# Nine picked fields instead of twelve in the third tile of an embedding kernel

### What does this kernel compute?

```python
B, M0, D = (256, 39, 16)          # the batch is 1024 here
e = jnp.stack([tbl_0[ids[:, 0]], ..., tbl_38[ids[:, 38]]], axis=1)
def _cin(inputs, weights):        # X0 = Xi = inputs
    for W in weights:             # 39*39 -> 128, then 39*128 -> 128
        z = jnp.einsum('bmd,bnd->bdmn', X0, Xi).reshape(..., M0 * mi)
        Xi = jnp.einsum('bdp,po->bod', z, W)
        res.append(Xi)
    return jnp.sum(jnp.concatenate(res, axis=1), axis=-1)
h = jnp.concatenate([z, dense_ctx], axis=1)
h = jnp.maximum(h @ W_top1 + b_top1, 0.0)
h = jnp.maximum(h @ W_top2 + b_top2, 0.0)
y = h @ W_top3
```

### What does the change do?

The third tile (t = 2) looks up nine fields by picks, in three picks, and gathers the other thirty. `HOT`, the largest count from the third tile on, follows: it goes from 12 to 9, and with it the size of four buffers, the array of ids that is broadcast to them, and how many of the 18 small tables lie in `hot_tables` or in `rest_tables`.

```diff
-LOOKED_UP = [18, 18, 12, 6, 6, 6, 6, 6]
+LOOKED_UP = [18, 18, 9, 6, 6, 6, 6, 6]
 PICKED_FIRST, PICKED_NEXT = 2, 2
 HOT = max(LOOKED_UP[2:])
```

### What did one profiled run look like?

One profiled execution on the slowest core, in us unless ns is written; L12 is line 12 of the kernel. 1 busy time (PEld: TensorE's weight loads), 2 busy tenths in 40 slices (PEclk: granted clock), 3 DMA queues, 4 the chain that ended last, 5 costly groups with the idle time before them and its releaser, 6 DMA issues.

```text
span 434.1 us, 9987 instructions
## 1 busy us (share of the span) xinstructions
PE 400.7 (92%) x4156; PEld 386.8 (89%) x4156; DVE 233.0 (54%) x389; ACT 138.8 (32%) x254; POOL 239.9 (55%) x238
## 2 busy tenths in 40 slices
PE   0717999998999999999999999999999999999987
PEld 0617999998999999999999999999999999999976
DVE  0767978669345744547354844556453834534111
ACT  3151035422523243333423223334333232322321
POOL 6777778777777777777777777777600000000000
PEclk9977899999999999999999999999999999999999
DMA  5864897874355316540454215540453024330000
GB/s 166 241 146 116 213 226 199 219 229 128 97 150 168 94 21 183 179 126 8 121 163 145 84 46 182 161 119 8 138 181 118 18 72 159 116 100 2 0 2 2
DMA packets 42699, 52.57 MB, mean 121 GB/s; under 512 B 9426, under 2 KB 22526, under 8 KB 42399
## 3 DMA queue, kind: packets, MB, share of 16 engines
q1 hardware_dynamic: 34361, 48.73, 36.9%
q0 software_dynamic: 7488, 1.93, 4.1%
q10 hardware_dynamic: 806, 1.28, 1.2%
HBM read 13.56 MB, written 0.00 MB: 31 GB/s over the span
## 4 chain that ended last, share of the span: by engine, by line
PE 76%; DMA 7%; POOL 5%; issue 4%; DVE 3%; SPq 3%; ACT 2%; DVEq 0%
PE acc L704 38%; PE top_ps L752 14%; PE wide L735 7%; POOL rows_sb L372 5%; DMA a_sb<-s_sb 4%; PE wide L683 4%; PE top_ps L776 3%; SPq L277 3%; PE xg_ps L752 2%; PE xg_ps L717 2%; DMA b_sb<-s_sb 2%; PE wide L820 2%; PE top_ps L767 1%; PE top_ps L766 1%; DVE z_sb L472 1%
## 5 line engine op out<-in xcount | busy, mean ns | idle before, releaser
L372 POOL DMA_INDIRECT rows_sb<-in_tbl,ids_sb x234 | 239.7, 1024 | 73.2 <-issue 71.0
L704 PE MATMUL acc<-w_sb,z_sb 117*128 117x128 f32 (+1 forms) x1792 | 232.8, 278 | 2.9 <-DVE z_sb L472 2.7
L704 PEld LDWEIGHTS acc<-w_sb,z_sb 117*128 117x128 f32 (+1 forms) x1792 | 215.1, 193 | 6.7 <-issue 4.7
L472 DVE TENSOR_TENSOR z_sb<-b_sb,a_sb 117x512 f32<-117x512 f32 x192 | 129.9, 695 | 97.0 <-PE acc L704 86.8
L604 ACT COPY g_sb<-wide 128x320 f32<-128x320 f32 x124 | 74.5, 752 | 63.8 <-PE wide L735 59.3
L752 PE MATMUL top_ps<-g_sb,w_sb 128*128 128x128 f32 x546 | 72.2, 275 | 0.0
L752 PEld LDWEIGHTS top_ps<-g_sb,w_sb 128*128 128x128 f32 x546 | 66.5, 192 | 0.0
L597 ACT COPY x1g_sb<-acc 128x512 f32<-128x512 f32 x32 | 18.8, 586 | 96.7 <-PE acc L704 80.2
L472 DVE TENSOR_TENSOR z_sb<-s_sb,a_sb 78x512 f32<-78x512 f32 x32 | 22.0, 689 | 34.4 <-DMA a_sb<-s_sb 19.2
L735 PE MATMUL wide<-xd_sb,x1g_sb 32*128 32x80 f32 x1024 | 36.4, 278 | 3.7 <-ACT x1g_sb L597 2.0
L735 PEld LDWEIGHTS wide<-xd_sb,x1g_sb 32*128 32x128 f32 x1024 | 31.7, 186 | 8.3 <-ACT x1g_sb L597 3.8
(11 more groups left out here) (85 smaller groups left out, 209.2 us busy)
## 6 DMA issues: line engine op xcount, KB each, us to landing
b_sb<-s_sb SPq DMA_DIRECT2D x95, 234.0 KB
a_sb<-s_sb SPq DMA_DIRECT2D x179, 78.0 KB
rows_sb<-in_tbl,ids_sb POOLq DMA_INDIRECT x234
small_ids_sb<-in_small_ids SPq DMA_DIRECT2D x2, 1152.0 KB
hot_ids_sb<-in_hot_ids SPq DMA_DIRECT2D x5, 384.0 KB
w_sb<-in_w SPq DMA_DIRECT2D x2, 640.0 KB
wt_sb<-in_wt SPq DMA_DIRECT2D x2, 512.0 KB
a_sb<-s_sb ACTq DMA_DIRECT2D x13, 78.0 KB
```

What stands on the lines that cost most here:

```text
L372: nc.gpsimd.indirect_dma_start(rows_sb[:, u, f * DIM:(f + 1) * DIM], None, tables[f], bass.IndirectOffsetOnAxis(ap=ids_sb[:, t, f:f + 1], ...
L472: nc.vector.tensor_tensor(z_sb[0:rows, slot, :], shifted, a_sb[0:rows, q % 2, n, :], ALU.mult).then_inc(z_ready, 1)
L704: last = nc.tensor.matmul(acc[c % 2][:, g * OUT:(g + 1) * OUT], z_sb[0:rows, slot, g * 128:(g + 1) * 128], w0_sb[0:rows, s, :], start=(s = ...
```

### How long did it take before?

| | |
|---|---|
| time, median of 3 runs | 438.22 us (438.15 to 438.87) |
| time of the profiled execution | 436.24 us |
| its span | 434.1 us |
| TensorE matmul busy | 400.7 us (92%) |
| VectorE busy | 233.0 us (54%) |
| ScalarE busy | 138.8 us (32%) |
| GpSimd busy | 239.9 us (55%), 234 gathers |
| mean granted TensorE clock | 0.984 |

### What was expected?

The prediction took VectorE to set the pace in this stretch, though TensorE is 92% busy over the span. 438.2 less 1.9 (earlier pair sums) less 0.1 (smaller broadcast) gave 436.2 us, range 435.2 to 438.2.

### What happened to the run time?

The kernel now needs 0.54% less time.

| | before | after |
|---|---|---|
| time, median of 20 runs each (us) | 438.91 (436.26 to 444.42) | 436.65 (434.77 to 438.21) |
| ratio to before, 95% interval | | 0.9946 (0.9922 to 0.9969) |
| time of the profiled execution (us) | 436.24 | 436.03 |
| its span (us) | 434.1 | 434.0 |

What follows compares the result with a forecast made beforehand.

Steps and rivals of the forecast that it cites:

- The mechanism: Middle of tile 1, preparing tile 2's rows: VectorE sets the pace; pair sums wait until the last pick is masked.
- The idle of 1.14 us ahead of the pair sums goes, and TensorE is free 0.85 us sooner: Tile 1, TensorE: without six matmuls of the fourth pick, TensorE is free at about 100.0 instead of 100.87 us.
- VectorE's round is worth 1.98 us, so the pair sums start about 1.9 us earlier: Tile 1, VectorE: one round of four operations goes, so the releasing mask ends at 99.9 instead of 101.9 us.
- the two ends meet: Before tile 1's pair sums: TensorE's stream and VectorE's last mask both end near 100.0 to 100.1 us.
- The gain lasts to the end: Behind the pair sums: TensorE runs almost without gaps and loads follow it, so the 1.9 us lasts.
- The added gathers do not matter: Tile 2: three added gathers move the last to about 97.6 us; slower case, late landing, about 440 us, chance 0.07.
- The smaller broadcast of ids may add a little: Broadcast of ids to the buffers: made smaller, it may add a few tenths of gain; counted as 0.1 us.

### Why was the prediction right?

The forecast was 436.2 us from 438.2, 2.0 us less; the medians are 436.65 from 438.91, 2.3 us less, and the ratio 0.9946 (0.9922 to 0.9969) stands for 1.4 to 3.4 us. The mechanism was the forecast one; that the two figures lie as near as 0.3 us is partly luck, as the interval is 2 us wide.

In a pick, TensorE fetches blocks of ten table rows for three fields with six matmuls; in a selection, VectorE takes one row out of each ten with four operations, of which the third, the mask, frees the bank of the pick. TensorE's pair sums (32 matmuls) reuse these banks. Ahead of the selections VectorE has a product that waits for a load.

The main cause: in the kernel before, the pair sums of tile 1 wait for four rounds of selection on VectorE that stand behind a late load, and the last round takes 1.98 us. The change takes one round off VectorE and one pick off TensorE; with the load as late as in the first trace of the kernel before, the round alone would give 1.1 us and only both together give 2.0. All eight traces (one execution each) fit two ends, of which the later one starts the pair sums:

| kernel (times in us) | picks, selections | first pick | product behind its load | pair sums | idle before them | first pick to pair sums | product to pair sums |
|---|---|---|---|---|---|---|---|
| before | 4, 4 | 91.15 | 92.97 | 102.01 | 1.14 | 10.86 | 9.04 |
| before, second execution | 4, 4 | 90.53 | 91.83 | 100.82 | 0.57 | 10.29 | 8.99 |
| pick left out alone | 3, 4 | 92.93 | 94.68 | 103.64 | 1.82 | 10.71 | 8.96 |
| selection left out alone | 4, 3 | 95.21 | 97.00 | 104.86 | none | 9.65 | 7.86 |
| selections a step earlier | 4, 3 behind the load | 93.54 | 96.56 | 103.55 | 0.29 | 10.01 | 6.99 |
| changed | 3, 3 | 93.08 | 94.21 | 101.91 | none | 8.83 | 7.70 |
| changed, no added gathers | 3, 3 | 92.72 | 94.94 | 101.98 | 0.37 | 9.26 | 7.04 |
| changed, ids as before | 3, 3 | 93.23 | 96.48 | 103.49 | 1.37 | 10.26 | 7.01 |

VectorE's end is 9.0 us behind the product with four selections and 7.0 with three. TensorE's end is the distance from first pick to pair sums less the idle: 9.65 to 9.72 us with four picks, 8.83 to 8.89 with three.

Times alone separate these kernels badly, as runs of one kernel lie up to 8 us apart, but much of that goes with the clock. The record has the mean granted clock of each run, from 0.965 to 0.984 here. By an estimate, a straight-line fit with one slope over 126 of these runs, a mean clock lower by 0.004 goes with 1.3 us more. At equal clock, each kernel then stands under the runs of the kernel before that were taken beside it (the changed kernel under all 47 of them) by:

| kernel | us less than before at equal clock (95% interval) | by the two ends, with the load as late as in the first trace of the kernel before |
|---|---|---|
| changed | 2.1 (1.5 to 2.8) | 2.0 |
| changed, no added gathers | 2.0 (1.2 to 2.8) | 2.0 |
| changed, ids as before | 1.8 (1.0 to 2.6) | 2.0 |
| selections a step earlier | 0.8 (-0.1 to 1.7) | 0.9 |
| selection left out alone | 0.7 (-0.1 to 1.5) | 1.1 |
| pick left out alone | 0.2 (-0.6 to 1.0) | 0 |

With the pick gone in both, taking the selection off too (ids as before, against pick left out alone) is worth 1.6 us (0.6 to 2.6) at equal clock.

Point by point:

- *The idle of 1.14 us ahead of the pair sums goes, and TensorE is free 0.85 us sooner.* Right in the profiled pair, and the two parts are shown apart. With the selection left out alone the idle went and 9.65 us remained, TensorE's stream (438.25 us, ratio 0.998, not clear of no change by itself). With the pick left out alone TensorE waited 1.82 us and the kernel took 439.89 us, ratio 1.0013. The idle is not gone for good, though: with nine fields and a later load it was 0.37 us (no added gathers) and 1.37 us (ids as before).
- *VectorE's round is worth 1.98 us, so the pair sums start about 1.9 us earlier.* Right as a distance in the profiled pair: 2.03 us less from the first pick (10.86 to 8.83); other executions gave 10.29 with the kernel before, and 9.26 and 10.26 with nine fields. Nor did the two ends meet, as was forecast: the last mask ended at 101.08, 0.8 us ahead of the pair sums. Not right as a time on the axis, 101.91 for the 100.0 to 100.1 that was forecast, because this execution of the changed kernel came to the first pick 1.93 us late. That is not shown to be the change's doing: five executions with twelve fields looked up came to it between 90.53 and 95.21 us, three with nine between 92.72 and 93.23.
- *The gain lasts to the end.* Right: 332.1 us from the pair sums to the end in the profiled executions of both kernels. In three of the six others a fall of the granted clock behind the pair sums made it 333.6 to 333.7.
- *The added gathers do not matter.* Borne out in the trace: the last gather started at 98.62 (97.6 was forecast), and the copy that needs it ran at 102.60 without a wait. Without these gathers the kernel took 435.97 us, ratio 0.9928 (0.9885 to 0.9971), which does not exclude a cost of some tenths to 2 us; at equal clock it came out no faster than the changed kernel (0.2 us slower, 0.6 faster to 1.1 slower).
- *The smaller broadcast of ids may add a little.* Open: with ids as large as before the changed kernel took 437.54 us, ratio 0.9955 (0.9923 to 0.9987), beside 0.9946 (0.9922 to 0.9969); at equal clock it is 0.4 us slower than the changed kernel (0.4 faster to 1.3 slower).

What the forecast did not see is that its gain hangs on when the load lands. By the two ends, the kernel before gains 10.86 - 8.83 = 2.03 us with the product 1.82 us after the first pick, but only 10.29 - 8.83 = 1.46 with 1.30 us. With a later load it would stay near 2.0 us by the same two ends, as VectorE's end then starts the pair sums in both kernels.

The medians' 2.3 us against the 2.0 forecast is within the interval and is not explained further. The granted clock has little part in it: its mean over the runs is 0.977 for the changed kernel and 0.976 to 0.977 for the kernel before, and at equal clock 2.1 us remain. Whether a longer idle makes the clock fall more often is not shown: it fell behind idles of 1.37, 1.64 and 1.70 us, but not behind one of 1.82.

### What carries over to other kernels?

Where one engine's work releases another's, take the release as the later of two ends and price both: here 1.98 us less on VectorE and 0.85 less on TensorE gave 2.0 us together, while leaving out the pick alone measured a ratio of 1.0013 (0.9973 to 1.0052). When runs differ by more than the gain, read it as a distance between two events of the same engine (first pick to pair sums), not as a time on the axis, and compare times at equal granted clock: with the ids as before that narrowed the gain from 0.6 to 3.4 us to 1.0 to 2.6. And before taking work away from a wait, see whether it can be moved into one: placing the same selections one step earlier, into VectorE's wait for a load, left 0.29 us of idle, where the kernel before had 1.14 and 0.57, with nothing removed (437.87 us, ratio 0.9971, 0.9937 to 1.0005).

### What did the runs show of the hardware?

TensorE's clock fell to the lower of its two levels (1.2 instead of 2.4 GHz) behind some short idles and not behind others of the same length. Behind 1.70 us of idle the changed kernel ran eight matmuls in 2.07 us, with a granted clock of 0.70 over 65 to 70 us, and in 1.06 us two groups later; with the selections a step earlier it fell at the same place behind 1.64 us (0.66 over 65 to 70 us). Behind 1.82 us, with the pick left out alone, eight matmuls took 1.16. The same group of 78 matmuls near the end, behind 1.76 and 1.77 us of idle, took 8.95 us in the changed kernel, with a granted clock of 1.00 over 419 to 423 us, and 10.57 us with the selections a step earlier, with 0.64. The three falls that lie behind the pair sums (ids as before, selections a step earlier, pick left out alone) cost 1.5 to 1.6 us each, not much less than the change was worth. The Trainium skill, "TensorE: Matmul & The Clock Gate", Part 1, gives two states of the clock, 1.2 GHz when idle and 2.4 GHz when busy; the trace agrees as far as it goes, with eight matmuls in 1.06 us and, behind a fall, in 2.07. It also says that the number of slow matmuls at a kernel's start differs between runs of the same kernel; here it was whether the clock fell at all, at the same place, that differed between executions.

A gather's row does not tell when its rows are there. In the kernel before, the last gather of tile 1 started at 56.62 us and its row lasted 0.94 us, yet the copy that needs it waited for the gathers until 64.26 us, behind a stretch (50 to 62 us) where the DMA engines were 99% busy; the last gather of tile 2 after the change had landed at most 102.60 - 98.62 = 4.0 us after it started. The Trainium skill, "Perfetto Trace Analysis", DMA Instruction — SWDGE (GPSIMD), says that the profiler ends such an instruction once its descriptors are written, not once the data has moved; the traces agree.
